# Scores before values in the last attention, and another order of the first two adder layers

**Trace summary.** One profiled execution on the slowest core, in us unless ns is written; L12 is line 12 of the kernel. 1 busy time (PEld: TensorE's weight loads), 2 busy tenths in 40 slices (PEclk: granted clock), 3 DMA queues, 4 the chain that ended last, 5 costly groups with the idle time before them and its releaser, 6 DMA issues.

```text
span 167.8 us, 3285 instructions; the slowest of 8 cores (165.6 to 167.8 us)
## 1 busy us (share of the span) xinstructions
PE 154.7 (92%) x1292; PEld 101.8 (61%) x1292; DVE 129.1 (77%) x320; ACT 97.7 (58%) x207; POOL 22.9 (14%) x45
## 2 busy tenths in 40 slices
PE   6997889869899999999999998899999997999983
PEld 2475766328587888855545543467665654768941
DVE  1783589997968999966689996599999986234772
ACT  4663587554215143533279995799999974440260
POOL 4349117140000004000000000000000004500000
PEclk9999999987999999999999999879999999999999
DMA  4603599500000000000000000000000000000001
GB/s 100 160 15 63 122 218 217 199 0 6 0 4 0 0 0 4 0 0 0 4 2 0 0 4 0 0 0 4 2 0 0 4 0 2 0 4 0 0 0 63
DMA packets 2995, 5.01 MB, mean 30 GB/s; under 512 B 1442, under 2 KB 2148, under 8 KB 2980
## 3 DMA queue, kind: packets, MB, share of 16 engines
q1 hardware_dynamic: 2208, 4.24, 10.5%
q10 hardware_dynamic: 772, 0.56, 1.3%
HBM read 4.48 MB, written 0.32 MB: 29 GB/s over the span
## 4 chain that ended last, share of the span: by engine, by line
PE 69%; DVE 20%; ACT 3%; issue 3%; DMA 2%; ACTq 1%; POOL 0%; DVEq 0%; POOLq 0%
PE PB L1186 18%; PE PB L1177 14%; DVE conv L797 6%; PE PB L1153 4%; PE PB L988 4%; PE PB L1307 3%; DVE top L742 2%; PE PB L1077 2%; DMA bias_rows<-postab 2%; PE PB L999 2%; PE PB L1050 2%; PE PB L1218 2%; DVE mag L697 2%; PE PB L1348 2%; PE PB L1379 1%
## 5 line engine op out<-in xcount | busy, mean ns | idle before, releaser
L861 DVE TENSOR_SCALAR prob<-t,adder_pack 128x512 f32<-128x512 f32 (+1 forms) x86 | 33.1, 460 | 0.4 <-PE PB L1186 0.3
L1186 PE MATMUL PB<-products,adder_pack 128*32 128x512 f32 x104 | 30.7, 620 | 0.4 <-ACT products L567 0.4
L1186 PE MATMUL PB<-prob,adder_pack 128*32 128x512 f32 x152 | 31.0, 624 | 0.0
L567 ACT ACTIVATE products<-PB,n3a 128x512 f32<-128x512 f32 x52 | 30.2, 821 | 0.5 <-DVE t L913 0.5
L1177 PE MATMUL PB<-prob,adder_pack 128*32 128x512 f32 (+1 forms) x110 | 20.7, 561 | 0.0
L1186 PEld LDWEIGHTS PB<-prob,adder_pack 128*32 128x32 f32 x152 | 14.4, 113 | 8.6 <-DVE prob L861 4.5
L1177 PE MATMUL PB<-products,adder_pack 128*32 128x512 f32 (+1 forms) x66 | 19.2, 554 | 0.0
L567 ACT ACTIVATE products<-t2p,n2a 128x512 f32<-128x512 f32 x27 | 16.7, 721 | 3.0 <-issue 3.0
L861 DVE TENSOR_SCALAR prob<-t2p,adder_pack 128x512 f32<-128x512 f32 x45 | 17.9, 477 | 0.1
L1153 PE MATMUL PB<-x2p,ffw 128*128 128x256 f32 x72 | 17.4, 382 | 0.0
L988 PE MATMUL PB<-zeros 128*128 128x512 bf16 x45 | 14.0, 447 | 1.3 <-POOL zeros L373 1.3
(11 more groups left out here) (277 smaller groups left out, 264.1 us busy)
## 6 DMA issues: line engine op xcount, KB each, us to landing
ffw<-in_dw SPq DMA_DIRECT2D x2, 576.0 KB, 9.0
late_pack<-in_late SPq DMA_DIRECT2D x1, 864.0 KB, 13.2
ffn_pack<-in_ffn SPq DMA_DIRECT2D x1, 594.0 KB, 8.4
adder_pack<-in_adder SPq DMA_DIRECT2D x1, 407.5 KB, 12.1
attn_pack<-in_attn SPq DMA_DIRECT2D x1, 386.0 KB, 7.1
bias_rows<-in_mask ACTq DMA_DIRECT2D x1, 320.0 KB, 6.7
x_raw<-in_x SPq DMA_DIRECT2D x2, 128.0 KB, 2.6
out<-result SPq DMA_DIRECT2D x2, 128.0 KB, 1.9
```

What stands on the lines that cost most here:

```text
L567: act.activation(slot[:, 0:PX] if len(src.shape) == 2 else slot, src, ACT.Abs, bias=bias, scale=0.5).then_inc(unit_act, 1)
L861: dve.tensor_scalar(slot[:, 0:PX] if len(src.shape) == 2 and src.shape[-1] == PX else slot, src, w, None, ALU.max).then_inc(unit_dve, 1)
L1186: ins = mm(PB[P1 * j:P1 * j + P1, 3], sel32[:, P1 - 1 - u % P1:2 * P1 - 1 - u % P1], slot, start=False, stop=False, tile_position=(0, P1 * ...
```

**Starting point.**

| what | value |
|---|---|
| median of 3 runs | 171.23 us (170.79 to 171.29) |
| profiled execution, its own time | 169.72 us |
| its span on the slowest core | 167.8 us (cores: 165.6 to 167.8) |
| mean granted TensorE clock of the cores | 0.98 to 0.999 |
| PE busy | 154.7 us (92%) |
| DVE busy | 129.1 us (77%) |
| ACT busy | 97.7 us (58%) |
| POOL busy | 22.9 us (14%) |
| chain that ended last | PE 69%, DVE 20%, ACT 3%, issue 3%, DMA 2% |

**Computes.**

```python
# block 1 (adder network): shift_conv is a convolution with weights rounded to powers of two
out = adder_conv(shift_conv(x, w1s), w1a)               # layer 1: 1x1, 32 channels
out = relu(bn(out, g1, b1, m1, v1))
out = adder_conv(shift_conv(out, w2s, pad=1), w2a, pad=1)  # layer 2: 3x3, 32 channels
out = relu(bn(out, g2, b2, m2, v2))
out = adder_conv(shift_conv(out, w3s), w3a)             # layer 3: 1x1, 128 channels
return relu(bn(out, g3, b3, m3, v3) + x)
# adder_conv: out[o, p] = -sum_c |patch[c, p] - w[o, c]|

# block 3 (attention over the 256 pixels of an image)
q, k, v = conv1x1(x, Wq, bq), conv1x1(x, Wk, bk), conv1x1(x, Wv, bv)
scores = einsum('bci,bcj->bij', q, k) * C ** (-0.5)
attn = softmax(scores, axis=2)
out = einsum('bcj,bij->bci', v, attn)
return x + conv1x1(out, Wo, bo)
```

**Patch.** The last attention gets its queries and keys for both images first, then the scores of each image and head under a semaphore step of their own, then the values; the maxima are taken per head, and the values are copied by ScalarE after the exponentials instead of by VectorE before the maxima. Scores and values change PSUM banks for this. In the first adder layer, image 0's gathering is cut after four units around image 1's variance, its sums are copied by ScalarE instead of VectorE, and the spread of image 1's norm comes before the fold. Image 0's second shift is done for two of its three rows ahead of image 1's first sums and for the third row after them. The two small matmuls for `mix` move behind image 1's fold, image 0's second sums ahead of the `wvo` matmuls, image 1's edges ahead of `mixer`, and two memsets from VectorE to GpSimd. Warming matmuls: one instead of two before image 1's first shift, two and two more around the folds of layer 2, three instead of six in the last attention.

```diff
--- before.py
+++ after.py
@@ -45,6 +45,7 @@
 
 DENSE_CUTS, HIDDEN_CUT, DEPTH_CUTS = (4, 6), 2, (3, 5)
 NORM2_CUTS, LATE_CUTS, SHIFT_CUT = (4, 7), (6, 8), 5
+AHEAD, SHIFT_AHEAD = 4, 2
 SECOND = (0, 2, 3, 1)
 BIASES_FIRST = 3
 SIDE = 2 * WS - 1
@@ -306,6 +307,14 @@
         def fine(b):
 
             return PB[:, 4 * b + 3, NPX - C4:NPX]
+
+        def pixel_scores(b, h):
+
+            return PB[:, 4 * b + 1 + 2 * h, 0:PX]
+
+        def value_rows(b):
+
+            return PB[:, 4 * b + 2, PX:PX + 2 * C]
 
         taps = [CENTRE] + [t for t in range(TAPS) if t != CENTRE]
         DIAG_ACT = (1, 3, 5, 7)
@@ -393,6 +402,10 @@
 
             for t in (x2p, hid, a1x, t2p, wv, py2):
                 pool.memset(t[:], 0.0).then_inc(zeroed, 1)
+            pool.wait_ge(zeroed, 13)
+            pool.memset(py1[C2:C2 + 1], 1.0).then_inc(zeroed, 1)
+            pool.memset(mix[C2:C2 + 1, 0:C2], 0.0).then_inc(zeroed, 1)
+            pool.wait_ge(zeroed, 15)
 
             def centre(m):
                 pool.wait_ge(dw_in[m], 16)
@@ -583,6 +596,8 @@
             first_units(0)
             squared_relu(1, 1)
             norm2(1)
+            summed(act, 1, 0)
+            act.copy(parts[:, 0], bank(0, 3)[:, 0:PX]).then_inc(parts_act, 1)
             first_relu(0)
             act.wait_ge(t1_dve, 1)
             first_units(1)
@@ -633,9 +648,12 @@
                 act.wait_ge(qk3_pe, b + 1)
                 act.activation(q_s[:, b], PB[:, 4 * b, 0:PX], ACT.Identity, bias=q_bias, scale=float(C) ** -0.5).then_inc(q3_act, 1)
             for b in range(B):
-                act.wait_ge(low3_dve, b + 1)
                 for h in range(2):
-                    act.activation(pix[:, b, h], PB[:, 4 * b + 1, PX * h:PX * h + PX], ACT.Exp, bias=low3[:, b, h:h + 1], accum_out=sum4[:, b, h:h + 1]).then_inc(exp3_act, 1)
+                    act.wait_ge(low3_dve, 2 * b + h + 1)
+                    act.activation(pix[:, b, h], pixel_scores(b, h), ACT.Exp, bias=low3[:, b, h:h + 1], accum_out=sum4[:, b, h:h + 1]).then_inc(exp3_act, 1)
+            for b in range(B):
+                act.wait_ge(vw_pe, b + 1)
+                act.copy(vw[:, b].rearrange("p h c -> p (h c)"), value_rows(b)).then_inc(vw_act, 1)
             for b in range(B):
                 act.wait_ge(turn3_pe, b + 1)
                 act.copy(pix_t[:, b, 0], PB[:, 4 * b + 3, 0:PX]).then_inc(pt_act, 1)
@@ -846,8 +864,6 @@
             def mixer():
 
                 dve.wait_ge(narrow_in, 16)
-                dve.memset(py1[C2:C2 + 1], 1.0).then_inc(mix_dve, 1)
-                dve.memset(mix[C2:C2 + 1, 0:C2], 0.0).then_inc(mix_dve, 1)
                 dve.tensor_copy(mix[0:C2, 0:C2], p1).then_inc(mix_dve, 1)
                 dve.wait_ge(fold_pe, 1)
                 dve.tensor_tensor(mix[0:C2, C2:C2 + C4], q2[:, 0:C4], PB[0:C2, 3, 0:C4], ALU.mult).then_inc(mix_dve, 1)
@@ -871,11 +887,6 @@
                 own.link(dve.tensor_tensor(wu[:, 0], wu[:, 1], fus[:, 1::KX], ALU.add))
                 dve.tensor_tensor(wu[:, 1], wu[:, 1], fus[:, 1::KX], ALU.subtract).then_inc(wu_dve, 1)
 
-            def first_sums(b):
-
-                summed(dve, 1, b)
-                dve.tensor_copy(parts[:, b], bank(b, 3)[:, 0:PX]).then_inc(parts_dve, 1)
-
             def edges(b):
 
                 dve.wait_ge(a1_act, b + 1)
@@ -887,7 +898,6 @@
             first_units(0)
             batch_norms()
             conv_points()
-            first_sums(0)
             norm2(1)
             norm2_end(1)
             edges(0)
@@ -896,9 +906,10 @@
             dve.wait_ge(t1_dve, 1)
             first_units(1)
             halves_second()
-            first_sums(1)
+            summed(dve, 1, 1)
+            dve.tensor_copy(parts[:, 1], bank(1, 3)[:, 0:PX]).then_inc(parts_dve, 1)
+            edges(1)
             mixer()
-            edges(1)
             halves_third()
             dve.wait_ge(c2_pe, 2)
             dve.tensor_copy(inside(t2p, 1), rows(bank(1, 2)[:, 0:PX])).then_inc(t2_dve, 1)
@@ -959,11 +970,10 @@
             for b in range(B):
                 dve.wait_ge(qk3_pe, b + 1)
                 dve.tensor_scalar(k_s[:, b], PB[:, 4 * b + 2, 0:PX], col("bk"), None, ALU.add).then_inc(k3_dve, 1)
-                dve.wait_ge(vw_pe, b + 1)
-                dve.tensor_copy(vw[:, b].rearrange("p h c -> p (h c)"), PB[:, 4 * b + 3, 0:2 * C]).then_inc(vw_dve, 1)
-            for b in range(B):
-                dve.wait_ge(score3_pe, b + 1)
-                dve.tensor_reduce(low3[:, b], PB[:, 4 * b + 1].rearrange("p (h n) -> p h n", h=2), AX.X, ALU.max, negate=True).then_inc(low3_dve, 1)
+            for b in range(B):
+                for h in range(2):
+                    dve.wait_ge(score3_pe, 2 * b + h + 1)
+                    dve.tensor_reduce(low3[:, b, h:h + 1], pixel_scores(b, h), AX.X, ALU.max, negate=True).then_inc(low3_dve, 1)
             for b in range(B):
                 dve.wait_ge(exp3_act, 2 * b + 2)
                 own.link(dve.reciprocal(rec4[:, b], sum4[:, b]))
@@ -1176,9 +1186,10 @@
                 started.add((where, g))
                 return mm(PB[lo:lo + P1, where, at:at + n], sel, src, start=first, stop=False, tile_position=(0, lo), skip_group_check=True)
 
-            def gather(layer, b=None):
-
-                for k, (l, tap, u, on, i) in enumerate(v for v in numbered if v[0] == layer and (b is None or v[1] == b)):
+            def gather(layer, b=None, lo=0, hi=None):
+
+                chosen = [v for v in numbered if v[0] == layer and (b is None or v[1] == b)]
+                for k, (l, tap, u, on, i) in list(enumerate(chosen))[lo:hi]:
                     pe.wait_ge(unit_act if on else unit_dve, i + 1)
                     slot = act_slot[:, i % ACT_SLOTS] if on else dve_slot[:, i % DVE_SLOTS]
                     if l == 3:
@@ -1195,15 +1206,15 @@
                 pe.wait_ge(x3_dve, b + 1)
                 mm(bank(b, 0)[:, 0:PX], shift1[:, :], x3[:, b], start=True, stop=True).then_inc(c1_pe, 1)
 
-            def first_layer(b):
+            def first_layer(b, count=OS):
                 pe.wait_ge(t1_act if b == 0 else t1_dve, 1)
                 add(4 * b + 3, 0, half8, t1[:, PX * b:PX * b + PX], PX)
                 add(4 * b + 3, 1, half_w1[:, :], ones[:, 0:PX], PX)
-                gather(1, b)
+                gather(1, b, 0, count)
 
             def fold_first(b):
 
-                pe.wait_ge(parts_dve, b + 1)
+                pe.wait_ge(parts_act if b == 0 else parts_dve, 1)
                 for dx in range(KX):
                     at, src = max(0, 1 - dx), max(0, dx - 1)
                     n = W - abs(dx - 1)
@@ -1211,16 +1222,17 @@
                              tile_position=(0, P1 * dx), skip_group_check=True)
                 ins.then_inc(fold1_pe, 1)
 
-            def shift_second(b):
+            def shift_second(b, some):
 
                 pe.wait_ge(edge_dve, 2 * b + 2)
-                for dy in range(KX):
-                    ins = mm(bank(b, 2)[:, 0:PX], shift2[:, dy], a1x[:, b, dy:dy + H], start=dy == 0, stop=dy == KX - 1)
-                ins.then_inc(c2_pe, 1)
-
-            def second_sums(b):
-
-                for t in range(TAPS):
+                for dy in some:
+                    ins = mm(bank(b, 2)[:, 0:PX], shift2[:, dy], a1x[:, b, dy:dy + H], start=dy == 0, stop=dy == KX - 1, skip_group_check=True)
+                if KX - 1 in some:
+                    ins.then_inc(c2_pe, 1)
+
+            def second_sums(b, some):
+
+                for t in some:
                     add(4, t % GR, half8, t2p[:, b, t // KX:t // KX + H, t % KX:t % KX + W], PX, PX * b)
 
             hidden(0)
@@ -1250,38 +1262,43 @@
             second(1, SECOND)
             pe.wait_ge(halves_dve, 1)
             pe.wait_ge(adder_in, 16)
-            first_layer(0)
+            first_layer(0, AHEAD)
             variance(1, 1, ysq_act, yvar_pe)
+            gather(1, 0, AHEAD)
+            spread(1, 1, rec2_dve, rep2_pe)
             fold_first(0)
-            spread(1, 1, rec2_dve, rep2_pe)
-            mm(PB[0:C2, 3, 0:C4], bn(bn_scale, 4, 0, C4).to_broadcast([C4, C2]), ident[0:C4, 0:C4], start=True, stop=True, tile_position=(0, 0))
-            mm(PB[C2:C2 + P1, 3, 0:C4], bn(bn_bias, 4, 0, C4).to_broadcast([C4, P1]), ident[0:C4, 0:C4], start=True, stop=True, tile_position=(0, C2),
-               skip_group_check=True).then_inc(fold_pe, 1)
-            keep_warm(0, 2)
+            keep_warm(0, 1)
             shift_first(1)
-            shift_second(0)
+            shift_second(0, range(0, SHIFT_AHEAD))
             first_layer(1)
+            shift_second(0, range(SHIFT_AHEAD, KX))
             for g in range(GR - 1):
                 add(4, g, zeros[:, 0:P1], zeros[:, :])
             pe.wait_ge(halves_dve, 2)
             add(4, 3, half_w2[:, :], ones)
             fold_first(1)
+            mm(PB[0:C2, 3, 0:C4], bn(bn_scale, 4, 0, C4).to_broadcast([C4, C2]), ident[0:C4, 0:C4], start=True, stop=True, tile_position=(0, 0))
```

(43 more changed lines are left out.)

**Estimate beforehand.** The end was taken as bound by a path through both images' matmuls, VectorE's maximum and ScalarE's exponentials, the adder layers by a full TensorE. 171.23 - 1.4 - 0.3 - 0.1 = 169.4 us, range 168.6 to 170.5.

**Effect.** The edit saved 0.51% of the run time.

| | before | after |
|---|---|---|
| median | 171.07 us (170.79 to 171.29, 4 runs) | 170.22 us (170.07 to 170.29, 4 runs) |
| ratio | 1 | 0.9949, 95% interval 0.9932 to 0.9966 |
| profiled execution, its own time | 169.72 us | 170.25 us |
| its span | 167.8 us | 168.2 us |

A forecast was written before the change was run, and what follows sets the result against it.

The forecast's parts named there:

- the last attention, forecast -1.4 us: End of the kernel: exponentials begin about 1.4 us earlier and still run back to back for 1.94 us; counted 1.4 us.
- 0.88 us for the value matmuls: Last attention: value matmuls, 0.44 us for each image, leave the path ahead of the softmax, 0.88 us.
- 0.3 us for copies: Last attention: image 0's keys and queries must still be copied and image 1's keys precede the first maximum, 0.3 us lost.
- the 0.44 us put for waiting for one head only: Last attention: the first maximum starts after the first half of the scores, half of 0.88 us or 0.44 us earlier.
- 0.35 was put: Last attention: the first maximum on VectorE is halved, saving 0.35 us of 0.70.
- value copies and warming matmuls: Last attention: value copies, on ScalarE behind the exponentials, and three warming matmuls fit into the wait for VectorE's scaling.
- the adder layers, forecast -0.3 us: First adder layer: image 1's first shift comes about 0.7 us forward, of which 0.3 us is kept because TensorE is full afterwards.
- The clock: forecast -0.1 us: Between layers 2 and 3 TensorE idles and a clock of 0.53 follows; four new warming matmuls may avoid it, 0.1 us.
- the strongest way to a slower kernel: Full adder stage or last attention: shifted waits bring granted clock near 0.5, ending at 171.9 us; chance of slower 0.04.

**Why the prediction was right in direction and its gain twice too large.**

The measured time, 170.22 us, lies within the range of 168.6 to 170.5 us, and faster was forecast. But 1.8 us were to be saved and 0.85 us were. The gain is that of the last attention; most of what is missing lies in the adder layers, which were to save 0.3 us and cost 0.19 us.

- **Main cause: the last attention, forecast -1.4 us, measured -1.24 us in the trace.** With the attention changed alone the kernel took 170.06 us against 171.41 us (ratio 0.992, 0.9891 to 0.9949), and the stretch from the first query matmul to the first output matmul went from 7.74 to 6.50 us. The exponentials began 1.36 us earlier, near the 1.4 us forecast, and the terms hold one by one. The scores start 2.03 us after the first query matmul and not 2.69, 0.66 us earlier, where 0.88 us for the value matmuls less 0.3 us for copies was put. The first maximum comes 0.63 us after them and not 1.07, which is the 0.44 us put for waiting for one head only. The step from the maximum to the first exponential is 0.46 us and not 0.72, 0.26 us where 0.35 was put. With each maximum made to wait for both heads' scores 0.97 us of the gain stayed. No run moved the value matmuls by themselves.
- **Failed step in the attention: value copies and warming matmuls were said to fit into the wait for VectorE's scaling.** They don't quite, and 0.12 us were lost by it: from the first exponential to the first output matmul it is 3.38 us after and 3.26 before. In the chain that ended last TensorE goes from the scores to the transposes without a wait, through 0.89 us of values and 0.65 us of warming matmuls, and so became the limit in place of the exponentials. The transposes start 0.81 us after image 0's scaling (162.45 - 161.64), where it was 0.50 (161.47 - 160.97). VectorE copies image 0's transposes for the outputs, and that copy starts 0.70 us after image 1's scaling (163.09 - 162.39), where it was 0.53 (162.41 - 161.88). In the kernel in which each maximum waits for both heads the exponentials come 0.43 us later, TensorE is done in time, and the same step takes 3.22 us. So 0.16 us of the earlier exponentials is used up in TensorE's queue. How much of it fewer warming matmuls would give back wasn't tried.
- **Failed step: the adder layers, forecast -0.3 us, measured +0.19 us.** It was said that image 1's first shift comes about 0.7 us earlier and that 0.3 us of this are kept, as part of image 0's second shift and the two small matmuls move into the stretch in which TensorE is full. The lead was 0.56 us, and 0.07 us were kept up to the start of layer 2's units; the other 0.26 us are the next point. The changed kernel with the old attention took 171.68 us against 171.41 us (ratio 1.0015, 0.9992 to 1.0038). That TensorE is full there was right; the mis-sized term is the two small matmuls. The two moves together were put at 0.4 us, and these two matmuls alone, named with 0.30 us and a little less, cost 0.77 us. With these two back in the wait ahead of image 1's first shift the stretch shrank from 16.55 to 15.78 us, and the kernel took 169.82 us against 171.41 us (ratio 0.9896, 0.9862 to 0.9931). That is 0.84 us less than the 16.62 us before, more than the lead, so the rest of the reordering, the late part of the second shift included, cost nothing. Of the 0.76 us that open between image 1's fold and image 0's second sums 0.40 are the matmuls; for 0.36 us they wait while the second pass of the `half_w` matmul is under way, which the second sums do not.
- **Missed cost: the warming matmuls around layer 2's folds.** Four were added, and only their benefit was counted, 0.1 us. The first pair, ahead of the folds, fits into the wait for VectorE's copy: from image 1's copy into `t2p` to the fold it is 20.12 us with it and without. The second pair stands between the folds and layer 3's shift, and that shift starts 1.52 us after the fold instead of 1.26; without it, 1.27 us. That is 0.26 us on every core.
- **The clock: forecast -0.1 us, not settled.** The low clock at the start of layer 3 cost up to 0.43 us: before, layer 3's sums took 31.05 us on the slowest core, which had it (granted clock 0.53 and then 0.62 in two windows of 2 us), and 30.62 us on one that didn't. On another core that had it nothing was lost: from layer 3's shift to the last attention it took 49.17 us, and 49.16 us on cores at full clock. In one profiled execution of each kernel it struck 3 and 5 of 8 cores in the two kernels without the warming pairs around layer 2's folds (before, and before with the new attention), 2 of 8 with the first pair alone, and 0, 3, 1 and 0 of 8 in the four kernels with both. So the pairs seem to lower its odds and don't exclude it; what that is worth on the slowest core, one profile of each can't price.
- **The sum.** -1.24 - 0.07 + 0.26 = -1.05 us on a core with no low clock in layer 3, and the measured 0.85 us off, with an interval of 0.58 to 1.16 us (ratio 0.9932 to 0.9966), agrees with it. Had the slowest core lost 0.43 us to the low clock in every execution before and in none after, 1.48 us would be off, which the interval excludes. With the two small matmuls left in their wait the stretches would, as an estimate, sum to -1.24 - 0.84 + 0.26 = -1.82 us, the size that was forecast. What was named as the strongest way to a slower kernel, new low clocks in the full adder stage or the last attention, didn't come about in the adder stage: the profiled execution shows a granted clock of 1.00 in every window from 44 to 152 us on all cores, and from the first query matmul to the first output matmul all took 6.49 to 6.51 us.

**What to carry to other kernels.**

Where an engine is full, a lead gained ahead of the full stretch survives only if nothing is moved into it; price what moves there by how it fits beside its neighbours, not by its own duration. Two matmuls of 0.40 us cost 0.77 us there and nothing in the wait from which they came. Warming matmuls belong where the next wait surely outlasts them: a pair that overran its wait by a quarter of a microsecond cost that on every core. At the end of a kernel, ask which result the longest serial chain needs first, and move everything else behind it; then check that what was moved is done before its engine is needed again, or that engine becomes the limit, as TensorE did here for 0.16 us.

**What was unexpected of the hardware.**

- Two small matmuls of 0.30 and 0.24 us, one 64 columns wide and one 32, opened a gap of 0.76 us. They started only at 82.47 us, while a pass of 512 columns to another 32-column group ran from 81.95 for 0.59 us; matmuls to 32-column groups began 0.17 us after the start of that same pass when they stood in the same place (82.45 against 82.28 us). The Trainium skill, in "TensorE: Matmul & The Clock Gate", Part 3 on packing small matmuls, says that matmuls on different tiles of the array run concurrently; the trace agrees for the 32-column sums, and shows the 64-column one behind the pass. It isn't the only one: in the rows shown each group of matmuls of another shape than the one ahead starts 0.07 us before that one's modelled end, the 96*128 shift behind the 128*32 sums (80.86 against 80.55 + 0.38) and the 128*32 sums behind the 32*32 matmul (82.87 against 82.70 + 0.24) as well as the 32*64 matmul behind the `half_w` pass (82.47 against 81.95 + 0.59). So the change of shape is the likely cause of the 0.36 us; matmuls of the same shape as their neighbours weren't tried in that place.
- At a granted clock of 1.00 the stretches compared here repeated within about 0.02 us from core to core and from kernel to kernel where the code was the same: the one from image 0's first shift to the copy of image 1's second shift into `t2p` was 16.54 to 16.56 us on all cores of the changed kernel and of that with the old attention. Single stretches of one trace therefore separate 0.1 us, where the whole time needs several runs to tell 0.3 us.
- What varies is ahead of the change. In the changed kernel's profiled execution the cores' spans run from 162.9 to 168.2 us, and from image 0's first shift to the first output matmul all take the same time within 0.1 us.
